# Scores and masks of a small-head causal attention on quarters of the TensorE array

### What is the reference?

```python
h = _layernorm(x, axis=-1) * (1 + ca) + sa
x = x + ga * _L0_attn_ref(h, L0_attn_W_attn, L0_attn_W_proj)
# in _L0_attn_ref, for each of the 4 sets g:
att = jnp.einsum('bhqd,bhkd->bhqk', q, k) * scale
att = jnp.where(causal, att, -jnp.inf)
att = jax.nn.softmax(att, axis=-1)
y = jnp.einsum('bhqk,bhkd->bhqd', att, v)
```

### Which lines change?

Score matmuls of the causal stage are issued in two halves of 64 output partitions (64 columns of the array), so that each uses a quarter of the array. A mask matmul reaches only the diagonal 64x64 quarter of a tile, with 64 columns a unit. The upper right quarter of a diagonal tile, which is masked as a whole, gets its -1e30 from a spare row: 1.0 in the first 64 queries, -1e30 in the last 64 keys of the same tile, written once at the start. A semaphore that nothing waits on is raised ahead of the score matmuls of each step (`side`). And the list of steps is in another order.

```diff
     "a0": [
         (2, "exp", 0, 0), (1, "max", 0, 0), (0, "norm"), (3, "turn", 1, 3), (2, "exp", 0, 1), (2, "drain", 0, 0),
-        (2, "exp", 0, 2), (1, "max", 0, 1), (2, "values", 0, 0, 0), (2, "values", 1, 0, 1), (2, "maxT", 1),
-        (1, "max", 0, 2), (2, "exp", 0, 3), (0, "xhat"), (2, "spread", 1), (3, "outT", 1), (2, "values", 2, 0, 2),
+        (2, "values", 0, 0, 0), (1, "max", 0, 1), (2, "exp", 0, 2), (2, "values", 1, 0, 1), (2, "maxT", 1),
+        (1, "max", 0, 2), (2, "exp", 0, 3), (0, "xhat"), (3, "outT", 1), (2, "values", 2, 0, 2), (1, "max", 0, 3),
...
     def pe_masks(self, pe, bank, which, units, at):
-        for n, cols in enumerate((slice(0, P), slice(P // 2, P)) if which == 0 else (slice(0, P // 2), slice(0, P))):
+        for n in range(2):
+            cols = slice(64 * n, 64 * n + 64)
             for half in range(2):
                 r = slice(64 * half, 64 * half + 64)
-                out = bank[:, half * 512:(half + 1) * 512].rearrange("p (u k) -> p u k", u=units)[:, :, at + cols.start:at + cols.stop]
-                mm = pe.matmul(out, self.res["half_ident"][r, n, :],
-                               self.res["half_masks"][r, 2 * which + n:2 * which + n + 1, cols].broadcast_to([64, units, cols.stop - cols.start]),
+                out = bank[cols, half * 512:(half + 1) * 512].rearrange("p (u k) -> p u k", u=units)[:, :, at + cols.start:at + cols.stop]
+                mm = pe.matmul(out, self.res["half_ident"][r, n, cols],
+                               self.res["half_masks"][r, 2 * which + n:2 * which + n + 1, cols].broadcast_to([64, units, 64]),
                                start=False, stop=True, skip_group_check=True)
+    def side(self, pe):
+        if self.a.kind != "causal":
+            return P
+        pe.sem_inc(self.quartered, 1)
+        return P // 2
...
# pe_max
-        w = nk * P
+        w, side = nk * P, self.side(pe)
...
-                mm = pe.matmul(bank[:, c:c + w], self.qT[slot][r, row + u, qt * P:(qt + 1) * P],
-                               self.kT[slot][r, (row + u) // a.sets, 0:w], start=(u == 0), stop=True, skip_group_check=True)
+                for q in range(0, P, side):
+                    mm = pe.matmul(bank[q:q + side, c:c + w], self.qT[slot][r, row + u, qt * P + q:qt * P + q + side],
+                                   self.kT[slot][r, (row + u) // a.sets, 0:w], start=(u == 0), stop=True, skip_group_check=True)
...
# pe_scores
+        side = self.side(pe)
...
-                out = bank[:, half * 512 + u * P:half * 512 + (u + units) * P].rearrange("p (u q) -> p u q", u=units)
-                mm = pe.matmul(out, self.kT[slot][r, head, keys], self.qT[slot][r, 4 * c + u:4 * c + u + units, queries],
-                               start=(u == 0), stop=True, skip_group_check=True)
+                for n in range(0, P, side):
+                    out = bank[n:n + side, half * 512 + u * P:half * 512 + (u + units) * P].rearrange("p (u q) -> p u q", u=units)
+                    mm = pe.matmul(out, self.kT[slot][r, head, keys.start + n:keys.start + n + side],
+                                   self.qT[slot][r, 4 * c + u:4 * c + u + units, queries],
+                                   start=(u == 0), stop=True, skip_group_check=True)
...
# begin_gpsimd
+        if self.a.kind == "causal":
+            pool.wait_ge(self.blank, 1)
+            for t in range(QT):
+                ins = pool.memset(self.packed_q[t][0:64, :, 6, 3 + t], 1.0)
...
# begin_vector
             ins = dve.memset(self.packed_k[t][:, :, 6, 0:3], -1.0)
+            if a.kind == "causal":
+                ins = dve.memset(self.packed_k[t][64:P, :, 6, 3 + t], BIG)
```

More of the change, by code:

```diff
@@ L607 @@
         (2, "exp", 0, 0), (1, "max", 0, 0), (0, "norm"), (3, "turn", 1, 3), (2, "exp", 0, 1), (2, "drain", 0, 0),
-        (2, "exp", 0, 2), (1, "max", 0, 1), (2, "values", 0, 0, 0), (2, "values", 1, 0, 1), (2, "maxT", 1),
-        (1, "max", 0, 2), (2, "exp", 0, 3), (0, "xhat"), (2, "spread", 1), (3, "outT", 1), (2, "values", 2, 0, 2),
-        (1, "max", 0, 3), (2, "turn", 0, 0), (2, "exp", 0, 4), (2, "exp", 0, 5), (1, "max", 0, 4), (3, "out", 1),
-        (2, "values", 3, 0, 3), (2, "drain", 0, 1), (0, "hT"), (1, "max", 0, 5), (0, "q", 0), (2, "exp", 0, 6),
@@ L612 @@
-        (2, "values", 4, 0, 4), (2, "drain", 0, 2), (2, "values", 5, 0, 5), (1, "max", 0, 6), (2, "exp", 0, 7),
-        (2, "turn", 0, 1), (2, "exp", 1, 0), (1, "max", 0, 7), (2, "values", 6, 0, 6), (2, "turn", 0, 2),
-        (0, "mid", 0), (2, "drain", 0, 3), (2, "values", 7, 0, 7), (1, "parts", 0), (1, "max", 1, 0), (1, "maxT", 0),
+        (2, "values", 0, 0, 0), (1, "max", 0, 1), (2, "exp", 0, 2), (2, "values", 1, 0, 1), (2, "maxT", 1),
+        (1, "max", 0, 2), (2, "exp", 0, 3), (0, "xhat"), (3, "outT", 1), (2, "values", 2, 0, 2), (1, "max", 0, 3),
@@ new lines @@
+        (2, "turn", 0, 0), (2, "exp", 0, 4), (2, "exp", 0, 5), (1, "max", 0, 4), (3, "out", 1), (2, "spread", 1),
+        (2, "values", 3, 0, 3), (0, "hT"), (1, "max", 0, 5), (2, "drain", 0, 1), (0, "q", 0), (2, "exp", 0, 6),
+        (2, "values", 4, 0, 4), (2, "drain", 0, 2), (2, "values", 5, 0, 5), (1, "max", 0, 6), (2, "turn", 0, 1),
+        (2, "exp", 0, 7), (2, "exp", 1, 0), (1, "max", 0, 7), (2, "values", 6, 0, 6), (2, "turn", 0, 2),
+        (0, "mid", 0), (2, "values", 7, 0, 7), (1, "parts", 0), (2, "drain", 0, 3), (1, "max", 1, 0), (1, "maxT", 0),
@@ L615 @@
         (2, "exp", 1, 1), (1, "max", 1, 1), (2, "exp", 1, 2), (0, "kv", 0), (0, "qpack", 0, 0),
         (2, "values", 8, 1, 0), (1, "max", 1, 2), (2, "exp", 1, 3), (2, "values", 9, 1, 1), (2, "turn", 0, 3),
-        (1, "max", 1, 3), (0, "kpack", 0), (2, "exp", 1, 4), (2, "exp", 1, 5), (2, "values", 10, 1, 2),
-        (2, "outT", 0), (2, "drain", 1, 0), (1, "max", 1, 4), (1, "spread", 0), (2, "values", 11, 1, 3), (0, "q", 1),
-        (2, "exp", 1, 6), (0, "mid", 1), (2, "values", 12, 1, 4), (1, "max", 1, 5), (2, "out", 0),
@@ L620 @@
[L620 to L628, removed]
+        (0, "kpack", 0), (1, "max", 1, 3), (2, "exp", 1, 4), (2, "exp", 1, 5), (2, "values", 10, 1, 2),
@@ new lines @@
+        (2, "outT", 0), (1, "spread", 0), (2, "drain", 1, 0), (1, "max", 1, 4), (2, "values", 11, 1, 3), (0, "q", 1),
+        (2, "exp", 1, 6), (0, "mid", 1), (2, "values", 12, 1, 4), (1, "max", 1, 5), (2, "values", 13, 1, 5),
+        (2, "out", 0), (1, "max", 1, 6), (2, "exp", 1, 7), (0, "qpack", 0, 1), (1, "max", 1, 7), (0, "kv", 1),
+        (2, "exp", 1, 8), (2, "values", 14, 1, 6), (2, "exp", 1, 9), (1, "max", 1, 8), (2, "exp", 1, 10),
+        (2, "turn", 1, 0), (2, "values", 15, 1, 7), (2, "drain", 1, 1), (2, "exp", 1, 11), (1, "max", 1, 9),
@@ new lines @@
+        (2, "exp", 1, 12), (2, "turn", 1, 1), (2, "values", 16, 1, 8), (1, "max", 1, 10), (0, "qpack", 1, 0),
+        (2, "values", 17, 1, 9), (1, "max", 1, 11), (2, "values", 18, 1, 10), (2, "values", 19, 1, 11),
+        (2, "drain", 1, 2), (2, "exp", 1, 13), (1, "max", 1, 12), (0, "qpack", 1, 1), (2, "turn", 1, 2),
+        (2, "exp", 1, 14), (1, "max", 1, 13), (2, "values", 20, 1, 12), (0, "kpack", 1), (2, "exp", 1, 15),
+        (1, "max", 1, 14), (2, "values", 21, 1, 13), (2, "values", 22, 1, 14), (2, "values", 23, 1, 15),
@@ L629 @@
+        (1, "max", 1, 15), (0, "ready"), (1, "parts", 1), (2, "drain", 1, 3)],
     "a3": [
@@ L708, in __init__ @@
         self.spread = [s.sem(f"spread{qt}") for qt in range(QT)]
+        self.quartered = s.sem("quartered")
         self.values_done, self.drained = s.sem("values_done"), s.sem("drained")
         self.chained = [s.sem(f"chained{k}") for k in range(4)]
-        self.cleared = s.sem("cleared")
+        self.cleared, self.blank = s.sem("cleared"), s.sem("blank")
         self.started, self.gates_ready = s.sem("started"), s.sem("gates_ready")
@@ L935, in begin_gpsimd @@
         for t in range(QT):
-            pool.memset(self.packed_q[t][:, :, :, :], 0.0)
+            ins = pool.memset(self.packed_q[t][:, :, :, :], 0.0)
+        ins.then_inc(self.blank, 1)
         for v in self.v:
@@ L958, in begin_vector @@
     def begin_vector(self, dve):
+        a = self.a
         self.norm.start(dve)
```

### Where does the old version spend its time?

One profiled execution on the slowest core, in us unless ns is written; L12 is line 12 of the kernel. 1 busy time (PEld: TensorE's weight loads), 2 busy tenths in 40 slices (PEclk: granted clock), 3 DMA queues, 4 the chain that ended last, 5 costly groups with the idle time before them and its releaser, 6 DMA issues. The chain is left out here.

```text
span 4241.6 us, 98937 instructions
## 1 busy us (share of the span) xinstructions
PE 3464.4 (82%) x35845; PEld 2417.8 (57%) x35845; DVE 3104.5 (73%) x7365; ACT 2156.4 (51%) x4430; POOL 382.2 (9%) x340
## 2 busy tenths in 40 slices
PE   5899999899899989999964456899779987677776
PEld 3555555555688856767653344566556656444444
DVE  5777777776699946666658877888568876777766
ACT  2666666666577634444433333677337761344431
POOL 1000000000000000000000001333013310100000
PEclk6999999999999979999987778999989999788888
DMA  3000000000100000000000000000000000000000
GB/s 102 3 4 4 4 4 4 5 4 4 37 0 0 0 36 2 2 2 2 2 15 0 0 23 0 16 0 0 14 6 1 0 3 0 17 3 3 3 2 20
DMA packets 30854, 36.77 MB, mean 9 GB/s; under 512 B 14456, under 2 KB 24720, under 8 KB 29200
## 3 DMA queue, kind: packets, MB, share of 16 engines
q1 hardware_dynamic: 30480, 31.55, 2.4%
HBM read 27.39 MB, written 2.18 MB: 7 GB/s over the span
## 5 line engine op out<-in xcount | busy, mean ns | idle before, releaser
L1021 DVE TENSOR_REDUCE a_row_max<-a_to_dve_bank 128x4 f32<-128x1024 f32 (+1 forms) x512 | 625.3, 1221 | 155.0 <-PE a_to_dve_bank L810 140.0
L912 ACT ACTIVATE res_arena<-a_to_act_bank 128x1024 f32<-128x1024 f32 x384 | 385.5, 1024 | 271.3 <-PE a_to_act_bank L810 130.7
L828 PE MATMUL a_to_dve_bank<-a_kT,a_qT 64*128 64x256 bf16 (+1 forms) x2560 | 216.1, 267 | 61.2 <-DVE a_row_max L1021 55.2
L3162 ACT ACTIVATE w_probs<-w_scores_bank,w_shift,w_inverse 128x128 f32<-128x128 f32 x512 | 191.8, 484 | 131.9 <-DVE w_shift L3273 131.9
L1660 ACT ACTIVATE a_probs<-a_scores_bank,a_shift 128x256 f32<-128x256 f32 (+1 forms) x512 | 211.3, 452 | 90.3 <-DVE a_shift L1717 88.8
L866 PE MATMUL a_outs<-res_arena,a_v 128*32 128x128 f32 x6144 | 252.4, 291 | 1.2 <-ACT a_featured L921 0.9
L1670 ACT COPY a_probsT<-a_turned_bank 128x512 f32<-128x512 f32 x192 | 116.6, 607 | 246.0 <-PE a_turned_bank L1584 245.9
L3190 POOL TENSOR_TENSOR w_inverse<-w_total,w_power 128x16 f32<-128x16 f32 x64 | 184.5, 2901 | 442.7 <-DVE w_total L3236 442.7
L847 PE MATMUL a_to_act_bank<-a_qT,a_kT 64*128 64x128 bf16 (+1 forms) x1792 | 206.9, 309 | 17.3 <-issue 12.1
L866 PEld LDWEIGHTS a_outs<-res_arena,a_v 128*32 128x32 f32 x6144 | 156.3, 114 | 83.9 <-issue 60.1
L903 ACT COPY a_qT<-a_to_act_bank 128x2048 bf16<-128x2048 bf16 (+1 forms) x96 | 151.7, 1581 | 64.3 <-PE a_to_act_bank L758 64.1
(11 more groups left out here) (388 smaller groups left out, 8706.6 us busy)
## 6 DMA issues: line engine op xcount, KB each, us to landing
res_gate<-gates SPq DMA_DIRECT2D x8, 1024.0 KB, 7.4
a_qT<-a_maxT SPq DMA_DIRECT2D x192, 8.0 KB
a_qT<-a_maxT SPq DMA_DIRECT2D x192, 2.0 KB
res_arena<-in_L_gate_up SPq DMA_DIRECT2D x1, 2048.0 KB
res_arena<-mod_rows SPq DMA_DIRECT2D x1, 2048.0 KB, 7.2
out<-res_x SPq DMA_DIRECT2D x1, 2048.0 KB, 8.7
cst_wmod<-in_L_wmod SPq DMA_DIRECT2D x4, 384.0 KB, 4.4
res_arena<-in_L_w SPq DMA_DIRECT2D x1, 1536.0 KB, 6.4
```

What stands on the lines that cost most here:

```text
L828: mm = pe.matmul(bank[:, c:c + w], self.qT[slot][r, row + u, qt * P:(qt + 1) * P], self.kT[slot][r, (row + u) // a.sets, 0:w], start=(u == ...
L912: to_act.emptied(self.nc.scalar.activation(self.probs[exps % 4][:, :, :].rearrange("p a q -> p (a q)"), bank[:, :], ACT.Exp, scale=self.a. ...
L1021: to_dve.emptied(dve.tensor_reduce(self.row_max[:, qt, :, row:row + units], bank[:, :].rearrange("p (a u k) -> p a u k", a=2, u=units), AX ...
L3162: ins = self.nc.scalar.activation(self.probs[t][:, c, g, :], scored[:, at_bank:at_bank + P], ACT.Exp, bias=self.shift[:, t, c, g:g + 1], s ...
```

### How fast was the old version?

| what | before |
|---|---|
| median of three runs (lowest, highest) | 4241.09 us (4234.27, 4243.06) |
| profiled execution, own time | 4243.5 us |
| its span | 4241.6 us |
| PE busy, share of the span, matmuls | 3464.4 us, 82%, 35845 |
| PEld busy (weight loads) | 2417.8 us, 57% |
| DVE busy, share, instructions | 3104.5 us, 73%, 7365 |
| ACT busy, share, instructions | 2156.4 us, 51%, 4430 |
| granted TensorE clock, mean | 0.905 |

### What was expected?

TensorE was taken to bound the first attention, VectorE close behind. Masks return 109 us, doubled score matmuls cost 31 and second-tile mask issue 18, leaving about 60, of which some 55 count: 4186 us, within 4120 to 4240.

### Did it help?

About level: a run takes 0.42% less time than it did.

| what | before | after |
|---|---|---|
| median of seven runs (lowest, highest) | 4243.06 us (4234.27, 4246.14) | 4225.6 us (4218.14, 4230.85) |
| ratio after/before, 95% interval | | 0.9958 (0.9949 to 0.9968) |
| profiled execution's span | 4241.6 us | 4220.4 us |
| VectorE's first instruction of the next stage | 1083.10 us | 1061.99 us |
| PE busy, matmuls | 3464.4 us, 35845 | 3387.6 us, 38661 |

The kernel became 17.5 us faster, where 55 us were forecast (4241 to 4186 us). All of it lies in the first attention: the next stage begins 1083.10 - 1061.99 = 21.1 us earlier, and the span is 21.2 us shorter.

The account below looks back on a forecast made before the run.

Parts of the forecast that it names:

- TensorE sets the pace in this stage, so time taken from the masks is on the path: First attention: TensorE busy 181.02 of 200 us against VectorE's 149.73, so time taken from masks lies mostly on the path.
- Masks shrink to a third of their columns, four quarters run together: Causal masks: 0.32 us in a first-tile maximum becomes about 0.11 us; 109 us less over all steps.
- Sixteen score matmuls cost 30 ns each, 0.24 us more in a first-tile maximum: First-tile maxima: score matmuls double from eight to sixteen at 30 ns apiece, adding 31 us over 128 maxima.
- Some 55 of 60 us come through, as VectorE comes close behind: First attention: of about 60 us TensorE time saved, some 55 us shorten the kernel, VectorE and its one bank following closely.
- The new order of steps is worth nothing: List of steps in the first attention: its new order was put at nothing.
- The strongest way to slower, that halves of columns don't overlap: 768 score steps gain 0.22 us each (169 us), masks return only about 55 us; near 4355 us, slower at 0.15.

### Why the direction was right and the gain a third of the forecast

The forecast was 55 us; measured were 17.5 us (ratio 0.9958, 0.9949 to 0.9968). The main cause of the difference is one moved step, some 22 of the 37.5 us that are missing. In the new order the release of six transfers, which bring the second tile's row maxima into the rows of the queries, comes later in a turn. TensorE reaches the exponential step that needs them first and stands: 13.0 us in 14 waits, two of them of 3.2 and 3.0 us. After the second its granted clock was 0.50 in the 5 us from 1028 us, and the same matmuls took longer (16 of them 1.08 us instead of 0.64). With that one step put back and all else as changed the kernel took 4199.76 us, ratio 0.9906 (0.9889 to 0.9922): 22 us less than the changed kernel by ratios. With the whole old order it took 4202.21 us, ratio 0.9900 (0.9884 to 0.9917), the same within the interval. The other 15 us are missing because a smaller share of TensorE's relief became time than was forecast; that is explained only in part.

Point by point:

- *TensorE sets the pace in this stage, so time taken from the masks is on the path.* Right in direction. But it was one of two. With VectorE reducing only half of each bank of scores, and quarters and order as before the change, the kernel took 4191.26 us, 54 us less (ratio 0.9875). Less work on either engine shortens the stage, in which TensorE was busy 90% and VectorE 75% of the time.
- *Masks shrink to a third of their columns, four quarters run together.* Right: the masks of a first-tile maximum went from 0.32 to 0.11 us, as worked out.
- *Sixteen score matmuls cost 30 ns each, 0.24 us more in a first-tile maximum.* Wrong: sixteen took 0.22 us, 14 ns each, no more than eight did. The 30 ns were the time of the streamed columns, not of the issue: 8 x 128 columns in two row halves are as many as 16 x 128 in four quarters, 512 in a row. Over the stage (from 120 us on, with the moved step put back) the masks' busy time fell from 268.1 to 169.7 us, 98 us where 91 were forecast (109 less 18 for the issue of the second tile's masks), and that of the score matmuls rose from 292.7 to 309.1 us, 16 us where 31 were. So TensorE's relief was mis-sized at 60 us: in the changed kernel its busy time fell by 77 us.
- *Some 55 of 60 us come through, as VectorE comes close behind.* This step failed too. From 120 us to the end of the stage PE's busy time fell from 876.0 to 794.8 us in the kernel with the step put back, 81 us, and the stretch only by 38.5 us (963.0 to 924.5); the rest is idle time, 129.7 us instead of 87.0. The wait for the reduction and its single bank is the largest part of the growth, 17.1 to 41.6 us. The Trainium skill, TensorEngine Tiling (Array Packing), section PSUM Bottleneck, warns of this: tiling speeds up TensorE but not the evacuation of PSUM, which may become the limit. The trace agrees as far as the wait goes (17.1 to 41.6 us).
- *But the reduction isn't the whole of it.* With the halved reduction and the old order, the quarters brought 46 us by ratios (0.9766 against 0.9875 without them), beside 43 us with the whole reduction, although PE's wait for it was 8.9 us and not 46.1. There PE's busy time fell by 71 us (840.2 to 768.8) and the stretch by 48.5 us (909.5 to 861.0). What holds back the remainder is open. The traces show many waits of about 1 us or less for VectorE and ScalarE in a fixed order, and the return of the loop, where three turns together lost some 4 to 8 us more than before (an estimate, below). A semaphore raised at each score step also came with the quarters. None of these was taken away by itself.
- *The new order of steps is worth nothing.* This is the step that failed the forecast most: a term put at nothing without a reason. With the quarters the order cost 22 us by the kernel's time, half of what they had brought. With the tiles of before, the new order left the kernel's time the same (4244.47 us, ratio 0.9998, 0.9987 to 1.0009), though in one profiled execution the stage ended 7.1 us later. TensorE waited for the transfers there too, 8.7 us in 14 waits, 2.7 us at most, against 13.0 us and 3.2 us with quarters. Why those waits leave the kernel's time as it was with the tiles of before stays open.
- *The strongest way to slower, that halves of columns don't overlap.* It didn't happen; 0.22 us for sixteen matmuls shows it.

Without the moved step the gain would have been 40 us, not far from the forecast of 55, but in part by luck: the relief was larger than forecast (81 us, not 60), and a smaller share of it came through (38.5 us, not 55).

### What carries over to other kernels?

A new order of steps that comes with a faster operation has to be priced by itself: look for the releases of transfers that it moves later, and set the landing time against the moment at which the freed engine will arrive. Where two engines hand a single bank to and fro, don't count on the whole of what one of them is relieved of, even if it's busy 90% of the time: here 38.5 of 81 us came through. The cheapest test of such a change is to run its parts apart, and then the one moved step that a new line of the waits names.

### What did the runs show of the hardware?

- Four quarters of 64x64 run together, weight loads and all: sixteen matmuls of 128 columns, each with a weight load of its own, took 0.22 us (540.32 to 540.54 us after the change), the time that four of 512 columns took (540.65 to 540.87 us).
- Changing from quarters to the whole array costs something: the masks of a maximum occupy 0.11 us where scores on quarters follow (540.54 to 540.65 us), and 0.24 us where transposes on the whole array follow (535.55 to 535.79 us). That is 0.13 us at such a change, an estimate from these two places:

```profile
535.55 0.31 PE L813 MATMUL a_to_dve_bank<-res_paired 64*64 64x256 bf16 x4
535.79 0.66 PE L787 MATMUL a_misc_bank<-res_ident,a_featured 128*128 128x128 f32 x4
```

- TensorE's granted clock fell behind some waits and not behind others. After waits of 3.22 and 3.00 us (changed kernel) and of 2.72 us (new order with the tiles of before) it was 0.50 in the next 3 to 5 us; after one of 1.79 us in that last kernel it was 1.00 in the next 5 us. In the kernel before, after 3.99 us of standing at 426.28 us, it was 0.81 in the stretch from 426 to 428 us and 0.50 only from 428 to 430 us.

- At the return of the unrolled loop, once in three turns, TensorE waits for nothing that the profile shows: before 3.99 to 4.15 us, after 3.7 to 4.1 us and a second time 1.6 to 1.9 us. From VectorE's cast of one tile's maxima to its cast of the next tile's, the stretch with the return took 24.8 to 24.9 us before, its like in other turns mostly 20.6. With quarters it was 24.7 to 25.7 us beside 19.6 (moved step put back) and 26.2 to 26.8 beside 19.6 (old order). That is 4.2 us a return before and about 5.5 and 6.9 us after, an estimate from these stretches, or 4 and 8 us more in the three returns. The longer program of TensorE (38661 matmuls instead of 35845) came with more instruction traffic, 4.69 MB instead of 4.33. That the second wait is the fetching of instructions wasn't tested.
